# Causal attention: the softmax denominators gathered in a PSUM bank by products with ones

**Trace summary.** How to read it: one execution, slowest core, us unless ns; L and a number is a source line. 1 busy time by engine, 2 the same in 40 slices (tenths; PEclk the granted TensorE clock), 3 DMA queues, 4 the chain that set the end, 5 groups by cost and what they waited for, 6 DMA issues and landing times. The chain is left out here.

```text
span 2500.3 us, 44151 instructions
## 1 busy us (share of the span) xinstructions
PE 2251.1 (90%) x13136; PEld 1398.2 (56%) x13136; DVE 1644.8 (66%) x3593; ACT 1248.9 (50%) x2333; POOL 597.7 (24%) x616
## 2 busy tenths in 40 slices
PE   5659999989999975659999999999999879999998
PEld 3235555555555535425555555555555369998997
DVE  3468886877868835768777777777777223444443
ACT  2215554544545540125666566666666635555554
POOL 0006775866767770110000000000000000000000
PEclk8759998999989977758999999999999979999999
DMA  6751131131113004740111101011100120011100
GB/s 184 243 135 43 48 78 45 48 81 45 48 50 77 14 19 174 285 131 5 42 39 35 31 31 35 31 49 34 35 31 10 39 90 22 31 35 35 31 9 14
DMA packets 66698, 153.92 MB, mean 62 GB/s; under 512 B 8508, under 2 KB 26052, under 8 KB 65924
## 3 DMA queue, kind: packets, MB, share of 16 engines
q1 hardware_dynamic: 66440, 150.75, 20.4%
HBM read 87.54 MB, written 62.91 MB: 60 GB/s over the span
## 5 line engine op out<-in xcount | busy, mean ns | idle before, releaser
L893 DVE TENSOR_REDUCE f_part_max<-f_ps_w 128x1 f32<-128x512 f32 x1024 | 633.5, 682 | 165.0 <-PE f_ps_w L693 165.0
L872 ACT ACTIVATE f_probs<-f_ps_s 128x512 f32<-128x512 f32 x1024 | 535.6, 603 | 311.9 <-PE f_ps_s L746 309.1
L872 ACT ACTIVATE a_probs<-a_ps_s 128x512 f32<-128x512 f32 (+3 forms) x768 | 352.7, 491 | 393.2 <-PE a_ps_s L748 247.2
L893 DVE TENSOR_REDUCE a_part_max<-a_ps_w 128x1 f32<-128x512 f32 (+3 forms) x768 | 386.4, 549 | 131.2 <-PE a_ps_w L695 104.3
L693 PE MATMUL f_ps_w<-f_many,f_one 96*128 96x512 f32 x1024 | 425.2, 433 | 26.5 <-DMA f_many<-k2h 26.5
L746 PE MATMUL f_ps_s<-f_one,f_many 100*128 100x512 f32 x1024 | 423.9, 426 | 5.6 <-issue 4.8
L593 POOL TENSOR_TENSOR a_sums<-a_sums,a_probs 128x512 f32<-128x512 f32 (+3 forms) x384 | 375.5, 1009 | 29.7 <-ACT a_probs L872 29.0
L746 PEld LDWEIGHTS f_ps_s<-f_one,f_many 100*128 100x128 f32 x1024 | 191.5, 191 | 251.1 <-ACT f_probs L872 138.4
L746 PE MATMUL a_ps_s<-a_many,a_one 97*128 97x512 f32 (+3 forms) x768 | 312.4, 427 | 17.1 <-issue 11.4
L693 PE MATMUL a_ps_w<-a_one,a_many 96*128 96x512 f32 (+3 forms) x768 | 297.8, 427 | 31.1 <-DMA a_one<-k1h 20.8
L766 PE MATMUL f_ps_o<-f_probs,f_v 128*32 128x512 f32 x2048 | 273.6, 606 | 0.5 <-ACT f_probs L872 0.5
(11 more groups left out here) (184 smaller groups left out, 2264.5 us busy)
## 6 DMA issues: line engine op xcount, KB each, us to landing
a_many<-q1h SPq DMA_DIRECT2D x32, 512.0 KB, 6.7
q1h<-q_hi SPq DMA_DIRECT2D x16, 512.0 KB, 2.7
q1l<-q_lo SPq DMA_DIRECT2D x16, 512.0 KB, 4.0
a_many<-q1l SPq DMA_DIRECT2D x16, 512.0 KB, 8.6
y<-a_y SPq DMA_DIRECT2D x32, 256.0 KB, 2.0
m_y<-y SPq DMA_DIRECT2D x4, 2048.0 KB, 8.0
v<-m_v_ext SPq DMA_DIRECT2D x4, 2048.0 KB, 8.2
f_v<-v SPq DMA_DIRECT2D x16, 512.0 KB, 3.4
```

The lines of the kernel that those rows point to most:

```text
L872: nc.scalar.activation(probs[:, k % NP, j, lo:HALF], ps_s[:, (GH * k + j) % NS, lo:HALF], ACT.Exp, scale=scale).then_inc(exp_done, 1)
L893: dve.reduce_max(part_max[:, i, j, kk:kk + 1], ps_w[:, bank, 0:width], AX.X).then_inc(work_free, 1)
```

**Old kernel.**

- Time, median of 3 runs: 2507.05 us (2496.62 to 2512.76)
- Span of the profiled execution, its own time: 2500.3 us
- Mean granted TensorE clock: 0.924
- Busy: TensorE: 2251.1 us, 90%
- Busy: VectorE: 1644.8 us, 66%
- Busy: ScalarE: 1248.9 us, 50%
- Busy: GpSimd: 597.7 us, 24%
- Causal attention: first and last exponential: at 179.0 and 923.5 us

**Computes.**

```python
attn = einsum('bqhd,bkhd->bhqk', q, k) / sqrt(64)     # 4 x 1024 rows, 16 heads, K and V through a latent of 32
attn = softmax(where(mask, attn, neg_inf), axis=-1)   # mask: key <= query
y = einsum('bhqk,bkhd->bqhd', attn, v)
```

**Patch.** VectorE and GpSimd no longer add up `probs`, and `sums`, with its waits and its two products with ones for each group, goes. Behind the value products of each key tile, TensorE multiplies the same `probs` by ones into a bank of its own, `ps_d`, which gathers the denominators over the tiles of a chunk. ScalarE copies that bank to `den`, right behind its copy of `ps_o`. The new bank is taken from the work banks, which are now three. The transposition and the reciprocal of the denominators come at steps 1 and 3 of a chunk in place of 3 and 4.

```diff
-    POOL_HEADS = GH - 1
-    AT_SUM, AT_DEN, AT_REC = (2, 3, 4) if causal else (None, 1, 3)
-    NW = 4 if causal else 3
+    AT_DEN, AT_REC = 1, 3
+    NW = 3
...
-        sums = sb("sums", [P, NC, GH, HALF]) if causal else None
+        ps_d = ctx.enter_context(nc.psum_tensor(f"{tag}_ps_d", [P, HALF], F32)) if causal else None
...
-        def add_up(eng, s, k, j):
...
-            eng.tensor_tensor(sums[:, ch, j, lo:HALF], so_far[:, lo:HALF], probs[:, k % NP, j, lo:HALF],
-                              ALU.add).then_inc(done, 1)
...
-            def sum_up(w, bank, s, ch):
...
-                for j in range(GH):
-                    last = pe.matmul(ps_w[R * j:R * j + R, bank, :], c["ones"][:, :], sums[:, ch, j, :],
-                                     start=True, stop=True)
...
                     # value_waits, at the first key tile of a chunk
                     wait_from(pe, raw_ready, s * NC + TILES[k][0])
+                    if causal:
+                        wait_from(pe, den_ready, s * NC + TILES[k][0])
...
                     # values
                     last = pe.matmul(ps_o[R * j:R * j + R, lo:HALF], lhs, probs[:, k % NP, j, lo:HALF],
                                      start=kt == 0, stop=k in ENDS)
+                if causal:
+                    for j in range(GH):
+                        last = pe.matmul(ps_d[R * j:R * j + R, lo:HALF], c["ones"][:, :], probs[:, k % NP, j, lo:HALF],
+                                         start=kt == 0, stop=k in ENDS)
                 last.then_inc(pv_done, 1)
...
-                    for j in range(POOL_HEADS if causal else 0):
-                        add_up(pool, s, k, j)
...
                 nc.scalar.copy(raw[:, ch, :], ps_o[:, :]).then_inc(raw_ready, 1)
+                if causal:
+                    wait_from(act, rec_ready, s * NC + ch)
+                    nc.scalar.copy(den[:, :], ps_d[:, :]).then_inc(den_ready, 1)
...
-                    if causal:
-                        last = k - NP + (TILES[k - NP][1] == 0)
-                        wait_from(act, pool_added, added(s, last, POOL_HEADS))
-                        wait_from(act, dve_added, added(s, last, GH - POOL_HEADS))
...
-            def take_sum(w, bank, s, ch):
-                dve.wait_ge(work_full, w + 1)
-                dve.tensor_copy(den[:, :], ps_w[:, bank, :]).then_inc(work_free, 1)
-                dve.wait_ge(work_free, w + 1)
-                dve.sem_inc(den_ready, 1)
```

More of the change, by code:

```diff
@@ L458, in attend @@
     DEN_COL = 0 if causal else HD2
-    POOL_HEADS = GH - 1
-    AT_SUM, AT_DEN, AT_REC = (2, 3, 4) if causal else (None, 1, 3)
-    NW = 4 if causal else 3
+    AT_DEN, AT_REC = 1, 3
+    NW = 3
     NLOAD = 6 if causal else 3 + 3 * GH
     KROWS = ROW_M + (1 if causal else GH)
-    ADDED = [sum(kt > 0 for _, kt in TILES[:k + 1]) for k in range(NCT)]
-    def added(s, k, heads):
-        return heads * (s * ADDED[-1] + (ADDED[k] if k >= 0 else ADDED[k + NCT] - ADDED[-1]))
     room = np.cumsum([0] + [2 * HALF - (max(0, (kt - 4 * ch) * P) if causal else 0) for ch, kt in TILES[:SPAN]])
@@ L490, in work_at @@
                     work.append(("den", ch))
-                if causal and k == first + AT_SUM:
-                    work.append(("sum", ch))
                 if k == first + AT_REC:
@@ L556, in attend @@
         raw_ready = sem("raw_ready")
-        pool_added = sem("pool_added")
-        dve_added = sem("dve_added")
         den_ready = sem("den_ready")
@@ L705, in turn_max @@
                 last.then_inc(work_full, 1)
-            def sum_up(w, bank, s, ch):
-                pe.wait_ge(pool_added, added(s, ENDS[ch], POOL_HEADS))
-                pe.wait_ge(dve_added, added(s, ENDS[ch], GH - POOL_HEADS))
-                wait_from(pe, work_free, w - NW + 1)
-                for j in range(GH):
-                    last = pe.matmul(ps_w[R * j:R * j + R, bank, :], c["ones"][:, :], sums[:, ch, j, :],
-                                     start=True, stop=True)
-                last.then_inc(work_full, 1)
             def turn_den(w, bank, s, ch):
@@ L785, in work @@
                             turn_max(base + n, bank, s + 1, what)
-                        elif kind == "sum":
-                            sum_up(base + n, bank, s - what, what)
                         elif kind == "den":
@@ L823, in _ @@
             values(s % NB, NCT - 1)
-            if causal:
-                sum_up(base, base % NW, s, 1)
-                base += 1
             turn_den(base, base % NW, s, 1)
@@ L928, in divide @@
                 dve.sem_inc(y_ready, 1)
[L930 to L936, removed]
             def step(s, buf, rnd, has_prev, has_next):
@@ L942, in step @@
                 for k in range(NCT):
-                    for at, (n, kind, what) in enumerate(uses[k]):
-                        if causal and at == len(uses[k]) // 2:
-                            add_before(s, k, has_prev)
+                    for n, kind, what in uses[k]:
                         bank = work_bank(not has_prev, buf, n)
@@ L952, in step @@
                             take_turned(base + n, bank, s + 1, nbuf, what)
-                        elif kind == "sum":
-                            take_sum(base + n, bank, s - what, what)
                         elif kind == "den":
@@ L958, in step @@
                             divide(base + n, bank, s - what, rnd, what)
-                    if causal and not uses[k]:
-                        add_before(s, k, has_prev)
             dve.memset(part_max[:, :, :, :], -3e38).then_inc(filled, 1)
@@ L972, in _ @@
             s, base = GROUPS - 1, work_base(GROUPS - 1) + plan(True, False)[1]
[L973 to L977, removed]
             invert(base, base % NW, s, 1)
```

**Estimate beforehand.** The prediction took TensorE to set the pace in the causal stage, with the adds beside that path. 2507 us plus 99 for net added products less 20 of idle time won back gave 2586 us, range 2545 to 2618.

**Outcome.** The edit cost 3.9% of the run time.

| | before | after |
|---|---|---|
| Time, median | 2505.88 us (4 runs) | 2602.2 us (2598.87 to 2604.2, 4 runs) |
| Ratio after/before, 95% interval | | 1.0387 [1.0363, 1.0411]: slower |
| Span of the profiled execution | 2500.3 us | 2599.7 us |
| Mean granted TensorE clock | 0.924 | 0.927 |
| Busy: VectorE, GpSimd | 1644.8, 597.7 us | 1478.5, 96.3 us |

The account below looks back on a forecast made before the run.

Parts of the forecast that it names:

- TensorE sets the pace, so its added products lengthen the stage: Causal stage: second products beside value products add 127 us, two removed a group save 28 us, net about +99 us.
- The adds lay beside the path, and their end gives back about 20 us: Causal stage: removing GpSimd's and VectorE's adds returns only what TensorE idled for them, about 20 us.
- half of the idle time: Whole causal stage: half of TensorE's idle time, about 20 us, was put as won back.
- The rival: Causal stage: hidden waits for adds and VectorE space TensorE's starts; 80 us won, about 2430 us; faster by over 1%: 0.05.
- Three work banks in place of four cost little: Work banks going from four to three could cost a little; no size was given.
- the sum: Whole kernel: 2507 + 99 - 20 = 2586 us.

**Why the prediction was right.**

The forecast was slower: 2507 us, plus 99 us for the products added to TensorE, less 20 us of its idle time won back, 2586 us with a range of 2545 to 2618. It came to 2602 us, 96 us over the kernel before.

**TensorE sets the pace, so its added products lengthen the stage: right, and the main cause.** In the causal stage TensorE was busy 614.7 of 650 us and its products followed each other without listed idle time. Twelve sets of products with ones for a group of heads take 8.0 us by their starts, and two sets of 0.88 us fall away: 6.2 us net for each of sixteen groups. With ten of the twelve sets left out of the kernel after, an ordinary group, away from the turns of the loop, took 43.1 us in place of 49.1, and the kernel 2481.6 us in place of 2602.2. With all twelve put into the kernel before, beside its adds, a group took 7.6 us more and the kernel 2615.8 us in place of 2502.3. The mean granted clock was the same before and after, 0.924 and 0.927.

The products of four heads run in the array together: eight of 512 columns, each about 0.6 us long, take 0.88 us from the start of one set to the start of the next. The Trainium skill, in "TensorEngine Tiling (Array Packing)", section "Key Properties", says that tiles operate independently and can load and multiply in parallel; the trace agrees, in these 0.88 us for eight. That is already in the price, and no second discount came for reading the same `probs` again: the products with ones took 0.97 us to the next score product, where the value products of the kernel before took 1.00.

**The adds lay beside the path, and their end gives back about 20 us: right.** With as many products with ones as the kernel before and no adds, the kernel was 20.7 us faster than before, ratio 0.9917 [0.9901, 0.9934]. In an ordinary group it is 1.0 us, and the waits that go are to be seen. TensorE's products for the maxima of the next group, from 250 to 900 us, in the kernel before; behind the last bar stands TensorE's idle time just before them:

```profile
L693 PE MATMUL a_ps_w<-a_one,a_many 96*128 96x512 f32 (+3 forms) x634 | 239.9, 412 | 9.7 <-DVE a_part_max L893 6.2 <-issue 2.5
...
L703 PE MATMUL a_ps_w<-ident,a_neg_max 128*100 128x128 f32 x112 | 17.4, 277 | 11.9 <-DVE a_neg_max L897 11.9
```

and the same two in the kernel after:

```profile
L659 PE MATMUL a_ps_w<-a_one,a_many 96*128 96x512 f32 (+3 forms) x584 | 220.7, 414 | 4.0
...
L669 PE MATMUL a_ps_w<-ident,a_neg_max 128*100 128x128 f32 x96 | 14.4, 273 | 0.0
```

VectorE ended 18.1 us of the 35 us that TensorE idled in that window of the kernel before; the transposition of the maxima no longer waits at all. The prediction put half of the idle time as won back without saying which half; that half of it was indeed waits for VectorE, and that 1.0 us a group and 9 us in the last one, less 7 us lost at the turns of the loop, come near 20 us, is in part luck.

More than 450 us of GpSimd's and 150 us of VectorE's work were taken away for that. The rival, that hidden waits for VectorE space TensorE's products and 80 us would be won, did not come: without the adds, and with as many products with ones as before, only 20.7 us were won, and 7.6 of 8.0 us showed up when the products were added beside the adds.

**Three work banks in place of four cost little: nothing speaks against it, but it was not measured alone.** The kernel with ten sets left out has three banks and was faster than the one with four, but it also has no adds.

**What the sum did not hold: the turns of the loop.** In the profiled executions, which lie 99 us apart, the three turns of the causal stage (its loop has three groups in its body and runs four times) cost 19 us more than before (56 against 37), and the non-causal stage, with the same instructions, took 14.5 us more at its own three turns. These 34 us stand in no term of the forecast. The time lies only 16 us over it (20 in the profiled executions) because the rest of the program became longer by 66 us and not by 79: among others the last group became 3 us shorter, and the parts outside the two attention stages 5 us. So the range held because it was wide enough for a cost that nobody had foreseen.

At a turn of the kernel before TensorE stood still for 3.6 to 4.0 us (at one of the three a second time, for 1.7 us); in the kernel after it stands for about 3 us, does one product, and stands again for 7.1 to 8.0 us. With the operand loads given out three key tiles later, and TensorE's instructions as they were, the second stand was 1.8 to 2.1 us and the causal stage 16.4 us shorter (795.5 against 811.9). So the second stand was for the most part time lost to those loads.

That TensorE waited there for its next instructions fits all that the traces show: no instruction released it, and all 53 such stands in the traces end 1.2 to 2.1 us after a packet of the DMA queue of kind "instruction" has landed. At the first turn of the kernel after two of these packets start 8.3 us apart with the loads between them, and 3.2 us apart with the loads given out later. In the kernel before the packet comes as late (403.8 and 411.6 us), but there TensorE works on meanwhile; in the kernel after it needs it after one product. That this is a matter of where the loop's code is divided into packets is argued and not shown. The Trainium skill, in "Runtime: NRT & Kernel Launch", section "Instruction fetch mechanics", says that a taken branch to code that isn't at hand must wait for a DMA fetch. The stands at the turns, each ended by such a packet, agree with that; that other loads draw it out is what the run with later loads shows beyond it.

What remains open is why the turns of the non-causal stage grew. In the kernel after TensorE stands there a second time, for 2.3 to 3.3 us, and this too ends 1.2 to 1.3 us after a packet of instructions has landed; the kernel before has no such second stand. Later loads did not change the stage (837.1 against 836.0 us). With ten sets left out it took little more than before (823.3 against 821.5), and with all twelve sets in the kernel before it took 834.9 us. The code ahead of it differs in length between these kernels; that this decides it was not tried.

**What to carry to other kernels.**

Work moved from engines with slack to the one that sets the pace cost nearly its full length here, however much it freed: 6 us a group were added to TensorE to save 1 us of waits. Price a product by the distance between starts in the trace, at every width it comes in, and count what is removed in the same unit. When the code of a long loop changes, look at its turns as well: a stand with no releaser, in a window full of DMA, can be shortened by giving the loads out later, and the DMA queue of kind "instruction" tells when the next instructions came.

**What the runs showed of the hardware that was not expected.**

Giving out the operand loads at the turn of the loop lengthened TensorE's second stand there from about 2 us to 7 to 8 us, because a packet of instructions of about 16 KB landed only as the loads ended, while in the kernel before the same loads at the same point cost only some microseconds in all (2495.3 against 2502.3 us). A change in one stage moved the time of a stage with unchanged instructions by 14.5 us, all of it at three turns of its loop.
